# Single rows for 7 and 8 tiles of the two layers by SyncE alone (were 23 and 24 tiles by SyncE and ScalarE)

**Profiler page.** The page is one execution under the profiler, slowest core; times in us unless marked ns, Lnnn a source line. Parts: engine busy times, 40 slices in busy tenths (PEclk is TensorE's granted clock), DMA queues, the critical chain, the costliest instruction groups (busy, mean ns, idle before and its releaser), DMA issues.

```text
span 2117.4 us, 44334 instructions
## 1 busy us (share of the span) xinstructions
PE 1537.8 (73%) x8834; PEld 1071.4 (51%) x8834; DVE 1462.6 (69%) x5227; ACT 930.9 (44%) x2832; POOL 1556.3 (74%) x1656
## 2 busy tenths in 40 slices
PE   6566667465454563554958988888898898998898
PEld 5444445343343342443746655555555555655566
DVE  8678777566565565565677877667776676776677
ACT  8544535352352442433457544444444344444442
POOL 7777777777777777777277777777777777777774
PEclk9766666656566667565669999999999999999998
DMA  7222222222222222222064555455554555545563
GB/s 203 55 57 58 57 58 58 56 57 58 56 57 58 57 57 57 57 56 55 14 180 113 145 144 130 132 143 144 145 144 127 134 143 145 129 132 142 146 175 91
DMA packets 113030, 213.29 MB, mean 101 GB/s; under 512 B 36223, under 2 KB 76580, under 8 KB 102773
## 3 DMA queue, kind: packets, MB, share of 16 engines
q0 software_dynamic: 51616, 106.59, 21.5%
q1 hardware_dynamic: 54921, 101.96, 17.2%
q10 hardware_dynamic: 6220, 1.91, 0.5%
HBM read 197.43 MB, written 12.88 MB: 99 GB/s over the span
## 4 chain that ended last, share of the span: by engine, by line
SPq 30%; POOL 25%; issue 17%; PE 13%; DVE 9%; DMA 3%; ACT 3%; DVEq 0%; ACTq 0%; POOLq 0%
POOL rows L439 22%; SPq L1237 21%; SPq L108 6%; DVE acc L639 3%; PE pair L899 3%; POOL rows L430 2%; PE pair L1335 2%; PE pair L1341 2%; DMA ea<-in_ea_t 2%; PE bank L1350 1%; SPq L1233 1%; PE bank L1361 1%; DMA rows<-table,index 1%; DVE onehot L634 1%; SPq L1232 1%
## 5 line engine op out<-in xcount | busy, mean ns | idle before, releaser
L1284 POOL DMA_INDIRECT acc<-table,index x806 | 763.6, 947 | 251.7 <-issue 241.7
L439 POOL DMA_INDIRECT rows<-table,index x759 | 720.4, 949 | 231.6 <-issue 228.9
L639 DVE TENSOR_TENSOR acc<-acc,pair 128x256 f32 x832 | 349.6, 420 | 2.7 <-issue 2.2
L1078 ACT ACTIVATE rows<-rows,edge_w 128x32 f32<-128x32 f32 x1618 | 349.4, 311 | 1.3 <-issue 0.4
L899 PE MATMUL pair<-onehot,rows 128*128 128x128 f32 x1618 | 336.5, 370 | 0.0
L1544 DVE TENSOR_TENSOR acc<-acc,bank 128x128 f32 x832 | 239.6, 288 | 130.3 <-PE bank L1361 37.6
L899 PEld LDWEIGHTS pair<-onehot,rows 128*128 128x128 f32 x1618 | 288.9, 267 | 55.1 <-ACT rows L1078 31.9
L1335 PE MATMUL pair<-ea,we 64*128 64x512 f32 x416 | 247.6, 677 | 90.7 <-DMA ea<-in_ea_t 90.7
L634 DVE TENSOR_SCALAR onehot<-iota_row,dst_rel 128x128 f32<-128x128 f32 x832 | 255.3, 308 | 75.1 <-PE pair L899 53.8
L1420 ACT ACTIVATE hidden<-pair,be 128x512 f32<-128x512 f32 x208 | 142.9, 687 | 370.7 <-issue 187.6
L1350 PEld LDWEIGHTS bank<-wn1b,ef 128*128 128x128 f32 x1664 | 234.1, 203 | 109.5 <-issue 109.5
(11 more groups left out here) (175 smaller groups left out, 1367.8 us busy)
## 6 DMA issues: line engine op xcount, KB each, us to landing
ts<-in_ts SPq DMA_DIRECT2D x52, 1024.0 KB
rows_x<-table SPq DMA_DIRECT2D x2176, 0.5 KB
rows_y<-table SPq DMA_DIRECT2D x2048, 0.5 KB
ea<-in_ea_t SPq DMA_DIRECT2D x52, 512.0 KB
rows_z<-table ACTq DMA_DIRECT2D x1024, 0.5 KB
acc<-table,index POOLq DMA_INDIRECT x806
moments<-table ACTq DMA_DIRECT2D x768, 0.5 KB
rows<-table,index POOLq DMA_INDIRECT x759
```

Source lines behind the costliest of these rows:

```text
L439: gp.indirect_dma_start(rows0[:, n % (RING * TG), :], None, table1, bass.IndirectOffsetOnAxis(index[:, n:n + 1], 0)).then_inc(half_in[g % ...
L639: dve.tensor_tensor(acc2[:, :, ds(v, P)], acc2[:, :, ds(v, P)], both_sums[n // TG % 2][:, :, n % TG * P:(n % TG + 1) * P], ALU.add).then_i ...
L1078: act.activation(row, row, ACT.Copy, scale=edge_w[:, r % 2, (g - SPANS[r][0]) * TG + t, h:h + 1]).then_inc(scaled0, 1)
L1284: gp.indirect_dma_start(rows[:, g % RG1, t, :], None, table, bass.IndirectOffsetOnAxis(index[:, n:n + 1], 0)).then_inc(gathered[g % RG1], 16)
```

**Timings so far.**

| what | value |
|---|---|
| time, median of 3 runs | 2118.66 us (2118.21 to 2121.0) |
| time of the profiled execution | 2119.16 us |
| its span | 2117.4 us |
| busy: PE, DVE, ACT, POOL | 1537.8, 1462.6, 930.9, 1556.3 us |
| chain that ended last, by engine | SPq 30%, POOL 25%, issue 17%, PE 13%, DVE 9% |
| chain that ended last, first lines | L439 22%, L1237 21%, L108 6% |
| indirect gathers of the first layer, L439 | 759, mean 949 ns |
| indirect gathers of the second layer, L1284 | 806, mean 947 ns |
| single rows by SyncE | 2176 and 2048 |
| single rows by ScalarE | 768 and 1024 |

**Reference program.**

```python
edge_index = jnp.stack([src, dst])
h = jnp.maximum(_layernorm(x), 0.0)
x = x + _L0_gnn_ref(h, src, dst, W, b_lin, alpha, bias)      # attention, 4 heads
h = jnp.maximum(_layernorm(x), 0.0)
x = x + _L1_gnn_ref(h, edge_index, edge_attr_64, edge_weight, ...)

# layer 0
x = nodes @ W + b_lin
sent, recvd = x[snd], x[rcv]
logits = leaky_relu(sum(concat([sent, recvd]).reshape(-1, H, 2 * C) * alpha), 0.2)
att = exp(logits - seg_max[rcv]) / segment_sum(exp(...))[rcv]
out = segment_sum(att * sent, rcv) + bias

# layer 1
ef = relu(edge_attr @ We1 + be1) @ We2 + be2
ef = ef * sigmoid(ts @ Wt + bt)
msg = relu(concat([x[row], ef]) @ Wn1 + bn1) @ Wn2 + bn2
out = segment_sum(msg, col) + x
```

**Modification.** The tiles that are fetched row by row become 7 in the first layer (groups 37, 62, ... 187) and 8 in the second (groups 31, 55, ... 199), all by SyncE. ScalarE fetches none. The other tiles go to the indirect gathers of GpSimd: 16 more in each layer. In the second layer `LINE_STEP` also sets how many single rows SyncE issues between two loads of `ea` and `ts`.

```diff
-LINE_TILES = [g * TG for g in (21, 29, 37, 53, 61, 77, 85, 101, 109, 117, 133, 141, 157, 165, 181, 189, 197)]
-LINE_STEP = 12
+LINE_TILES = [g * TG for g in range(37, 208, 25)]
+LINE_STEP = 24
 LINE_TILES1 = [g * TG for g in range(LINE_STEP + 7, GROUPS, LINE_STEP)]
...
-ACT_TILES0 = [SPANS[r][0] * TG + 1 for r in range(ACT_TURNS + 2, TURNS, ACT_TURNS)]
+ACT_TILES0 = []
...
-ACT_TILES = [g * TG for g in range(ACT_STEP + 2, GROUPS, ACT_STEP)]
+ACT_TILES = []
```

**Estimate beforehand.** GpSimd's unbroken gathers, about 1.25 us each, were taken to bound both layers. 2118.7 plus 40 for the added gathers, minus 1 in the first layer and 6 at the end, gave about 2152 us, between 2144 and 2160.

**Outcome.** The kernel now needs 1.8% more time.

| | before | after |
|---|---|---|
| time, median of 8 runs | 2119.5 us (2117.01 to 2122.2) | 2158.27 us (2156.14 to 2160.51) |
| time of the profiled execution | 2119.16 us | 2157.45 us |
| its span | 2117.4 us | 2155.6 us |
| gathers of GpSimd in the two layers | 759 and 806 | 775 and 822 |
| instructions in the profile | 44334 | 35851 |

The kernel became slower by 38.8 us, or 1.8%: the ratio of the times is 1.0182, with a 95% interval of 1.0171 to 1.0193.

The account below looks back on a forecast made before the run.

Parts of the forecast that it names:

- 16 more gathers in each layer, at 1.25 us each: 20 us a layer: GpSimd's solid block of gathers in each layer: 16 more tiles at about 1.25 us lengthen each block by 20 us.
- the ring: GpSimd's gathers in both layers: the ring was said to have held them up for 4.0 us in all.
- The two layers add: Both gather blocks: 20 us more in each layer, 40 us in all, as no other engine can shorten a gather.
- Little to give back in the first layer: End of first layer: the next turn can't start without the last gather, so only 0 to 3 us come back.
- About 6 us given back at the end, as the edge attributes come on time: End of second layer: last add some 5 us behind the last gather instead of 12, giving back about 6 us.
- It had been held by late edge attributes: Second layer's arithmetic: held by edge attributes that SyncE loads between its single rows, up to 2017 us.
- The strongest way to the other side: Gathers in both layers: pitch falls with single rows from 1.25 to 1.22 us, giving 48 us, near 2104; faster had chance 0.01.

**Why the prediction was right, and where its reasons were not.**

**The main cause.** The kernel is slower because 32 tiles more go through GpSimd's indirect gathers, which were already issued back to back in both layers, every 1.254 to 1.255 us. With 32 gathers left out of the kernel after and everything else as in it, the kernel took 2112.58 us, 4.7 us less than the 2117.32 us of the kernel before on that chip, where the whole change added 38.8 us.

**16 more gathers in each layer, at 1.25 us each: 20 us a layer.** Right. The distance from first to last gather grew by 21.7 and 21.4 us. Of that, 16 x 1.255 is 20.1. For the rest, the shortest gather took 943 ns after and 940 before; 3 ns over the 759 gathers of the first layer would be 2.3 us. In other executions of kernels with the new division of the tiles the shortest was 939 or 940 again, so this is not shown to come from the change. The forecast, 2152 us (2144 to 2160) and so slower by 1.6%, fell short of 2158.27 by 6; by the profiled spans, 3.1 us of that lie in the blocks (43.1 measured for 40), 0.9 between the layers (0.1 given back for 1) and 1.1 at the end (4.9 for 6). The rest is mostly a base of 2119.5 us for 2118.7. The prediction counted 4.0 us in all for which the ring held GpSimd up; that is the second layer alone, and the first had 2.8 us more, too little to matter.

**The two layers add.** Right. With the first layer alone put back the kernel took 2135.75 us, with the second alone 2136.01, against 2117.32 before: 18.4 and 18.7 us, 37.1 together.

**Little to give back in the first layer.** Right: from the last gather of the first layer to the first of the second it was 70.5 us before and 70.4 after.

**About 6 us given back at the end, as the edge attributes come on time.** The size was nearly right, the reason wrong. The last full add of sender rows started 2106.5 - 2094.7 = 11.8 us behind the last gather before, and 2144.8 - 2137.8 = 7.0 after. From that add to the end it was 10.9 and 10.8 us, so the 4.9 us given back are all lag of the arithmetic, as forecast. But with the second layer's single rows put back, TensorE's matmuls again waited 97.1 us for late edge attributes, and the add still started only 2121.4 - 2114.8 = 6.6 us behind. With only the first layer put back the edge attributes were on time and the add was 9.8 us behind. The step that failed is "It had been held by late edge attributes".

The traces show what stood in its place. In the kernel before, the lateness was gone ahead of the end: VectorE stood idle for 4.16 us before the first add of the last ten groups (198 to 207). By the program that add needs TensorE's product for its group (the matmuls of L1350 at 2056.00 below) and the group's gathered rows; the product was done, so it was the rows that were missing. VectorE's first and last add of these ten groups, before (start us, us, engine line, operation, and in brackets the idle time and its end):

```profile
2061.50 0.69 DVE L1529 TENSOR_TENSOR pre<-bank,acc 128x512 f32<-128x512 f32 x1 [4.16 <-issue]
...
2106.49 0.69 DVE L1529 TENSOR_TENSOR pre<-bank,acc 128x512 f32<-128x512 f32 x1
```

and after:

```profile
2103.84 0.69 DVE L1529 TENSOR_TENSOR pre<-bank,acc 128x512 f32<-128x512 f32 x1 [3.21 <-issue]
...
2144.76 0.69 DVE L1529 TENSOR_TENSOR pre<-bank,acc 128x512 f32<-128x512 f32 x1
```

From the first of these adds to the last it is 45.0 us before and 40.9 after, while the gathers for the same groups take 41.4 and 41.3 us. So 4.1 of the 4.9 us lie in this stretch. What lengthened it before is TensorE's granted clock, as its timeline before shows (columns as above):

```profile
2056.00 1.05 PE L1350 MATMUL bank<-wn1b,ef 128*128 128x128 f32 x8
...
2060.78 1.05 PE L1350 MATMUL bank<-wn1b,ef 128*128 128x128 f32 x8
2065.13 2.05 PE L1361 MATMUL bank<-onehot,msg 128*128 128x128 f32 x8 [3.29 <-DVE x_rows L1564]
2066.97 1.92 PE L1370 MATMUL bank<-wn,acc 128*128 128x128 f32 x8
2068.82 2.07 PE L1335 MATMUL pair<-ea,we 64*128 64x512 f32 x2
...
2076.30 1.12 PE L1335 MATMUL pair<-ea,we 64*128 64x512 f32 x2
```

After 3.29 us of waiting the two matmuls of L1335 take 2.07 us, and at 2076.30 they take 1.12 again: half the clock (1.2 of 2.4 GHz) for some 9 us. In all six kernels the stretch goes with the clock that was granted in it:

| kernel | first to last add of the last ten groups, us | granted clock | last add behind the last gather, us |
|---|---|---|---|
| before | 45.0 | 0.89 | 11.8 |
| after | 40.9 | 1.00 | 7.0 |
| after, first layer put back | 45.1 | 0.89 | 9.8 |
| after, second layer put back | 41.4 | 1.00 | 6.6 |
| after, no single rows | 43.8 | 0.92 | 7.1 |
| after, 32 gathers left out | 40.9 | 1.00 | 6.1 |

The profile's lines for these stretches, in the same order (the stretch, its length, busy us and instructions of PE, PEld, DVE, ACT, POOL, then granted clock, DMA share and GB/s):

```profile
2061.50:2106.49 44.99, 40.51 (x227) 30.16 (x226) 34.71 (x99) 15.27 (x23) 25.90 (x28) 0.89 0.33 89
2103.84:2144.76 40.92, 37.30 (x233) 28.04 (x232) 33.96 (x99) 15.28 (x23) 26.49 (x28) 1.00 0.38 100
2081.21:2126.35 45.14, 39.97 (x223) 29.81 (x224) 34.76 (x100) 15.28 (x23) 27.46 (x30) 0.89 0.33 91
2080.01:2121.45 41.44, 40.26 (x251) 30.13 (x250) 34.47 (x101) 15.38 (x23) 27.24 (x29) 1.00 0.42 125
2112.27:2156.07 43.80, 40.25 (x232) 29.69 (x231) 34.09 (x99) 15.27 (x23) 28.48 (x31) 0.92 0.34 96
2058.86:2099.78 40.92, 36.72 (x232) 27.78 (x231) 34.08 (x99) 15.28 (x23) 27.27 (x29) 1.00 0.36 101
```

At the full clock the ten groups take 40.9 to 41.4 us, with a fall of the clock among them 43.8 to 45.1. The gathers for these groups take 41.2 to 42.6 us, hardly longer, so the lag that a fall leaves has no time to go away. The falls don't follow the single rows: the kernel with only the first layer put back has one, though its second layer is as after, and the kernel with the second layer's single rows put back has none. So the size of this term came out nearly right by luck. This is read from one execution of each kernel, and no run forced the clock: why a fall lies in the stretch in three of the kernels and not in the others stays open, and so does the remaining 0.8 us, by which the first of the ten adds before was further behind its last gather (8.2 us against 7.3). All of it is an eighth of the effect. The Trainium skill, in "TensorE: Matmul & The Clock Gate", Part 1, says that a gate passes a share of the 2.4 GHz pulses by how busy the array has been; the fall right behind a wait agrees with that.

**The strongest way to the other side.** The rival of the prediction, a pitch of the gathers that shrinks with the single rows, did not come: it was 1.254 and 1.255 us before and 1.257 after.

**What to carry to other kernels.**

When several engines share the issuing of transfers, find the one whose issues follow each other without a gap, and count its items: here each of the 32 tiles moved onto it cost its full pitch of 1.25 us, while taking 32 tiles of work from the other two queues gave back 4.7 us (1.1 to 5.1), and not all of that is shown to be theirs. The busy share doesn't show this: GpSimd read 74%, one point above TensorE, and yet had no time left, since 0.3 us of issue between two gathers counts as idle. A queue that leads the chain that ended last (SyncE, 30%) may be one of two paths of like length, and then taking its work away buys next to nothing, and buys a loss where the work goes to the other path.

**What the runs showed of the hardware.**

- One indirect gather of 128 rows held GpSimd for 944 to 947 ns (median), plus 0.3 us to the next, in both layers, with 6,016 single-row DMAs of the two other queues in the kernel (23 and 24 tiles of 128) or next to none. The Trainium skill, in "Perfetto Trace Analysis", DMA Instruction — SWDGE (GPSIMD), says that the end shown for such an instruction is the end of descriptor generation and not of the data's movement. The trace agrees: one gather's landing appears in the chain before as a piece of 3.49 us of its own, longer than the gather's instruction.
- The Trainium skill, in "DMA: Bandwidth & Descriptors", Issuing engines are not separate DMA queues, says that issuing from several engines saves only the sequencer's issue time, "which is usually small relative to the DMA itself". This case agrees in so far as the cost of the change lies in GpSimd's issuing: with 32 tiles more on it, its two blocks of gathers grew by 43.1 us, and the kernel by 38.8 of 2158. How that compares with the DMAs' own time no run here shows.
- TensorE's granted clock fell to half behind a wait of 3.29 us in the kernel before, and stayed there for about 9 us of unbroken work. Waits of like length went either way: with no single rows a fall came behind a wait of 2.37 us, and with the 32 gathers left out none behind one of 2.65 us. Such a fall made the last ten groups of the second layer 2.4 to 4.2 us longer.
